# Attention and feed-forward block: a lead of nine rows, a column fold in two parts, and another order of the transfers

## What was changed

The lead of the row pass goes from ten rows to nine, so each row falls one block later against the blocks of the head. Eight of the 16 rows are nine blocks wide, the others eight; one of the wide ones is now row 14 and not row 6, and the wait for the copied maxima stands at row 14. The fold is done in two parts, the upper eight column blocks and the lower eight, spread over the rows 3, 4 and 5 of the next head; before, all sixteen were folded at row 5. The queue issues the store of the last head ahead of the first transpose, and the sums, reciprocals and projection loads ahead of the second and third transpose and of the maxima; before, they came behind the maxima. ScalarE copies the maxima behind the second Exp of block 13 and not behind the first.

```diff
--- before.py
+++ after.py
@@ -31,10 +31,10 @@
 XS = 256.0
 HTOP = 2.0 ** 14
 
-AHEAD = 10
+AHEAD = 9
 MAX_AT = 13
-FOLD_AT = 5
-WIDE = (0, 1, 2, 3, 4, 5, 6, 15)
+FOLD_AT = (3, 4, 5)
+WIDE = (0, 1, 2, 3, 4, 5, 14, 15)
 WARM = 16
 
 
@@ -361,7 +361,7 @@
 
             n = NBLK * (a - 1) + i
             eng.wait_ge(s_r, NA + n)
-            if i == WIDE[-1]:
+            if i == WIDE[-2]:
                 eng.wait_ge(s_mc, a)
             pieces = []
             for j in range(2):
@@ -562,8 +562,8 @@
                 j0, j1 = ((SPAN, SPAN + NCH), (SPAN + NCH, NBLK), (0, SPAN))[n]
                 s0 = (j0 + SPAN * (a % 2)) % NBLK
                 sp.wait_ge(s_cw, NBLK * (a - 1) + (SPAN + NCH - 2, NBLK - 2, NBLK)[n])
-                if n == 0:
-                    wait(sp, s_ft, 4 * (a - 1))
+                if n != 1:
+                    wait(sp, s_ft, 8 * (a - 1) - (4 if n == 0 else 0))
                 sp.dma_start_transpose(col_t[:, j0:j1, :], planes[:, 1, s0:s0 + j1 - j0, :].rearrange("p s n -> p (s n)")).then_inc(s_ct[n], 16)
 
             def store_o(h):
@@ -615,19 +615,19 @@
                 if h + 2 < NH:
                     sp.wait_ge(s_b, NE * h)
                     load_head(h + 2, (h + 2) % ROT)
+                store_o(h - 1)
                 if h + 1 < NH:
                     columns_over(h + 1, 0)
-                store_o(h - 1)
-                if h + 1 < NH:
-                    columns_over(h + 1, 1)
-                    columns_over(h + 1, 2)
-                    max_rows_in(h + 1, (h + 1) % ROT)
                 if h in PIECE_AT:
                     sums_in(PIECE_AT[h])
                 if h - 2 in PIECE_AT:
                     recip_out(PIECE_AT[h - 2])
                 if h in PAIR_AT:
                     load_pair(PAIR_AT[h])
+                if h + 1 < NH:
+                    columns_over(h + 1, 1)
+                    columns_over(h + 1, 2)
+                    max_rows_in(h + 1, (h + 1) % ROT)
             sums_in(2)
             recip_out(2)
             h0 = H + HC
@@ -913,35 +913,52 @@
                 own = planes[:, 1, j0:j0 + b - 1, :]
                 dve.tensor_tensor(own, own, planes[:, 2:b + 1, slot(a, i), :], ALU.max).then_inc(s_cw, 1)
 
-            def halve(a, n, size):
-                wait(dve, s_ft, 4 * (a - 1) + n)
-                dve.tensor_tensor(col_t[:, :, 0:size], col_t[:, :, 0:size], col_t[:, :, size:2 * size], ALU.max).then_inc(s_ft, 1)
-
-            def fold(a):
-                halve(a, 1, P // 4)
-                halve(a, 2, P // 8)
-                dve.wait_ge(s_ft, 4 * (a - 1) + 3)
-                dve.tensor_reduce(col_max[:, :], col_t[:, :, 0:P // 8], AX.X, ALU.max, negate=True).then_inc(s_ft, 1)
-                dve.wait_ge(s_ft, 4 * a)
+            def halve(a, part, n):
+
+                size = P >> (n + 1)
+                if n == 0:
+                    for c in ((0, 1), (2,))[part]:
+                        dve.wait_ge(s_ct[c], 16 * a)
+                else:
+                    dve.wait_ge(s_ft, 8 * (a - 1) + 4 * part + n)
+                t = col_t[:, (SPAN, 0)[part]:(NBLK, SPAN)[part], :]
+                dve.tensor_tensor(t[:, :, 0:size], t[:, :, 0:size], t[:, :, size:2 * size], ALU.max).then_inc(s_ft, 1)
+
+            def across(a, part):
+                halve(a, part, 2)
+                dve.wait_ge(s_ft, 8 * (a - 1) + 4 * part + 3)
+                j0, j1 = ((SPAN, NBLK), (0, SPAN))[part]
+                dve.tensor_reduce(col_max[:, j0:j1], col_t[:, j0:j1, 0:P // 8], AX.X, ALU.max, negate=True).then_inc(s_ft, 1)
+
+            def both(a):
+                dve.wait_ge(s_ft, 8 * a)
                 dve.wait_ge(s_r, NA + NBLK * a)
                 dve.wait_ge(s_mp, 2 * a)
                 dve.scalar_tensor_tensor(out=neg_max[:, :], in0=row_max[:, a % 2, :], scalar=-1.0, in1=col_max[:, :],
                                          op0=ALU.mult, op1=ALU.min).then_inc(s_m, 1)
 
+            def fold(a, n):
+                if n == 0:
+                    halve(a, 0, 0)
+                    halve(a, 0, 1)
+                elif n == 1:
+                    across(a, 0)
+                else:
+                    halve(a, 1, 0)
+                    halve(a, 1, 1)
+                    across(a, 1)
+                    both(a)
+
             def between(a, i):
 
                 if i == 0 and a > 1:
                     columns_step(a - 1, NBLK - 1)
                 if i == 1 and a > 1:
                     columns_round(a - 1)
-                if i == FOLD_AT and a > 1:
-                    for n in range(3):
-                        dve.wait_ge(s_ct[n], 16 * (a - 1))
-                    halve(a - 1, 0, P // 2)
                 if i > 1:
                     columns_step(a, i - 1)
-                if i == FOLD_AT and a > 1:
-                    fold(a - 1)
+                if i in FOLD_AT and a > 1:
+                    fold(a - 1, FOLD_AT.index(i))
 
             stats_of(0)
             reach_of_q()
@@ -1008,10 +1025,8 @@
                     recip(0 if a < H + HC else 1)
             columns_step(NH - 1, NBLK - 1)
             columns_round(NH - 1)
-            for n in range(3):
-                dve.wait_ge(s_ct[n], 16 * (NH - 1))
-            halve(NH - 1, 0, P // 2)
-            fold(NH - 1)
+            for n in range(len(FOLD_AT)):
+                fold(NH - 1, n)
 
             def add_y(n, lasts):
                 r = resid[:, 2 * n:2 * n + 2, :]
@@ -1151,7 +1166,7 @@
                         if x == 0 and not (first and kb < 2):
                             act.wait_ge(s_pv, NBLK * h + kb - 1)
                         act.activation(prob[kb % 2][:, x * W:(x + 1) * W], pb[x], ACT.Exp, scale=exp_scale).then_inc(s_e, 1)
-                        if x == 0 and kb == MAX_AT and not last:
+                        if x and kb == MAX_AT and not last:
                             copy_max(h + 1)
                         if x and kb == 0 and not first:
                             evacuate(h - 1)
```

## The program it belongs to

```
xn  = layernorm(x)
z   = layernorm(xn, g, b)
q, k, v = split(z @ w_in.T + b_in);  k = q
attn = softmax(q @ q.T / sqrt(16));  o = attn @ v
ffn = gelu(xn @ ternary(W1).T + b1) @ ternary(W2).T + b2
out = x + (o @ w_out.T + b_out) + ffn
```

## Baseline

| what | value |
|---|---|
| median of 3 runs | 1434.01 us (1431.64 to 1439.67) |
| the profiled execution | 1433.03 us, span 1431.2 us |
| PE busy | 1242.5 us, 87% |
| DVE busy | 1167.1 us, 82% |
| ACT busy | 1119.0 us, 78% |
| granted TensorE clock, mean | 0.956 of full speed |
| Exp (ACT L1153) | 1024 of 1028 ns |
| row pass (DVE L897) | 496 of 1290 ns, and 83 ns for each accumulator read |
| column steps (DVE L906) | 465 of 606 ns |
| fold, halvings (DVE L918) | 93 of 466 ns |

### Profiler output for the unedited kernel

One profiled execution on the slowest core, in us unless ns is written; L12 is line 12 of the kernel. 1 busy time (PEld: TensorE's weight loads), 2 busy tenths in 40 slices (PEclk: granted clock), 3 DMA queues, 4 the chain that ended last, 5 costly groups with the idle time before them and its releaser, 6 DMA issues.

```text
span 1431.2 us, 24369 instructions
## 1 busy us (share of the span) xinstructions
PE 1242.5 (87%) x9136; PEld 395.0 (28%) x9136; DVE 1167.1 (82%) x2050; ACT 1119.0 (78%) x1260; POOL 122.8 (9%) x215
## 2 busy tenths in 40 slices
PE   7899985999999989889898889897977799888988
PEld 4666542222222222122222222221211122221234
DVE  7868789889988989789889889888877788887543
ACT  6564640889989999889889889887877788987954
POOL 2000005100000000000000000002102200002200
PEclk9999997899999999999999999999989899999999
DMA  6012000034446443444434444345543444445131
GB/s 233 16 39 73 30 16 0 16 46 51 51 46 52 48 48 48 42 44 48 45 46 48 56 46 49 46 49 73 59 66 48 61 46 48 47 46 74 53 117 64
DMA packets 94968, 76.46 MB, mean 53 GB/s; under 512 B 72664, under 2 KB 78200, under 8 KB 94594
## 3 DMA queue, kind: packets, MB, share of 16 engines
q1 hardware_dynamic: 94274, 73.26, 35.9%
q10 hardware_dynamic: 576, 1.65, 0.3%
HBM read 41.29 MB, written 16.77 MB: 41 GB/s over the span
## 4 chain that ended last, share of the span: by engine, by line
PE 33%; DMA 22%; DVE 20%; issue 18%; ACT 4%; SPq 2%; DVEq 1%; POOL 0%; ACTq 0%; POOLq 0%
DMA columns_t<-score_arena 15%; PE ps L399 10%; PE ps L411 6%; DMA qry<-q_parts 6%; DVE score_arena L906 6%; DVE score_arena L897 5%; PE ps L378 4%; PE ps L1173 3%; DVE columns_t L918 3%; PE ps L1242 3%; ACT w L1153 2%; PE ps L1188 2%; DVE part_max L879 2%; PE ps L483 2%; PE ps L464 1%
## 5 line engine op out<-in xcount | busy, mean ns | idle before, releaser
L1153 ACT ACTIVATE w<-ps 128x1024 f32<-128x1024 f32 x1024 | 981.2, 1028 | 143.7 <-PE ps L411 113.2
L897 DVE TENSOR_SCALAR_CACHE_REDUCE score_arena<-ps 128x1152 f16<-128x1152 f32 (+1 forms) x496 | 640.1, 1290 | 154.8 <-PE ps L378 92.0
L399 PE MATMUL ps<-w,v_ones 128*32 128x512 f32 x3968 | 550.0, 626 | 5.6 <-ACT o_evacuated L1135 5.6
L411 PE MATMUL ps<-qry,key 50*128 50x512 f16 x1984 | 407.0, 397 | 7.1 <-ACT w L1153 1.1
L378 PE MATMUL ps<-qry,key 48*128 48x512 f16 x1426 | 214.0, 338 | 134.8 <-DVE score_arena L897 75.5
L906 DVE TENSOR_TENSOR score_arena<-score_arena 128x768 f16<-128x768 f16 (+1 forms) x465 | 281.6, 606 | 0.1
L411 PEld LDWEIGHTS ps<-qry,key 50*128 50x128 f16 x1984 | 112.1, 94 | 527.5 <-ACT w L1153 433.9
L378 PEld LDWEIGHTS ps<-qry,key 48*128 48x128 f16 x1426 | 71.5, 95 | 217.3 <-DVE score_arena L897 133.4
L399 PEld LDWEIGHTS ps<-w,v_ones 128*32 128x32 f32 x3968 | 80.6, 109 | 130.5 <-issue 129.5
L675 POOL COPY v_ones<-v_all 128x128 f32<-128x128 f32 x64 | 25.6, 401 | 756.6 <-PE ps L399 756.6
L1173 PE MATMUL ps<-score_arena,w 128*128 128x256 f16 x512 | 60.0, 273 | 6.2 <-DVE w L873 6.2
(11 more groups left out here) (149 smaller groups left out, 594.3 us busy)
## 6 DMA issues: line engine op xcount, KB each, us to landing
key<-q_parts SPq DMA_DIRECT2D x64, 128.0 KB
qry<-q_parts SPq DMA_DIRECT2D x64, 128.0 KB
o_heads<-o_evacuated SPq DMA_DIRECT2D x31, 256.0 KB, 9.6
resid<-in_x SPq DMA_DIRECT2D x8, 512.0 KB, 14.1
q_parts<-score_arena SPq DMA_DIRECT2D x16, 256.0 KB, 2.5
key<-q_parts SPq DMA_DIRECT2D x64, 64.0 KB
qry<-q_parts SPq DMA_DIRECT2D x64, 64.0 KB
out<-resid SPq DMA_DIRECT2D x7, 512.0 KB, 2.7
```

What stands on the lines that cost most here:

```text
L399: mm = eng.matmul(pv[32 * c:32 * c + 2 * D, :], vst[:, kb, :], prob[kb % 2][:, c * BANK:(c + 1) * BANK], start=(kb == 0), stop=(kb == NBLK ...
L411: mm = eng.matmul(pb[x][:, j * BANK:(j + 1) * BANK], key[v][r:r + KROWS, kb * P:(kb + 1) * P], qry[v][r:r + KROWS, c * BANK:(c + 1) * BANK ...
L897: dve.tensor_scalar(planes[:, 0:w, slot(a, i), :], pr[:, 0:w * P].rearrange("p (b n) -> p b n", n=P), 1.0 / SHIFT, None, ALU.mult, ALU.max ...
L1153: act.activation(prob[kb % 2][:, x * W:(x + 1) * W], pb[x], ACT.Exp, scale=exp_scale).then_inc(s_e, 1)
```

## Expected

No single engine was taken to set the pace: VectorE and ScalarE nearly fill a head, with stalls shared by all three engines. Lead 24 plus projection order 21 minus split fold 9 gave 36 us less: 1398 us, range 1376 to 1422.

## Timing with the edit

Change in run time: -1.5%.

The changed kernel takes 1413.53 us, the median of 4 runs (1411.57 to 1419.17), against 1436.84 us for the kernel before on the same chips (1431.64 to 1439.88). The ratio is 0.9848, with a 95% interval of 0.9802 to 0.9893: about 22 us faster. The profiled execution took 1411.57 us, its span is 1409.7 us.

The account below looks back on a forecast made before the run.

Parts of the forecast that it names:

- The main cause: Transfer queue: projection loads no longer ahead of the head's loads give back 3 to 4 us in six heads, 21 us.
- the term for the lead of nine rows: Row 0 of the row pass: loads and first transpose get one more block, 1 us in 24 heads, 24 us.
- The move of the copy: ScalarE, block 13: copy behind the second Exp hides about as much wait as the later fold adds; no gain taken.
- the later fold: Fold ends in block 12, not 11, so TensorE stands at the transpose of the maxima for some 1.5 us.
- The split fold: VectorE: four more instructions, an estimated 0.3 us a head, 9 us lost over 30 heads.
- The prediction's rival: Later fold costs 2 us in 30 heads, projection loads move their wait to transposes; about 1460 us; chance slower 0.10.
- 33 us of work on VectorE and 32 us on ScalarE: Attention part: work VectorE and ScalarE hold in a head of some 35 us, the rest being a few stalls.

## Review

### Why the prediction was right, and which of its terms were not

The measured 1413.5 us lie in the range of 1376 to 1422 us, and it is faster as forecast. The point of 1398 us was too low: 36 us were forecast against 22 us measured by the ratio of 0.9848.

**The main cause was in the sum, and of about its size.** The main cause is the order on the transfer queue: projection loads no longer stand ahead of the next head's loads and first column transpose. The prediction gave this 21 us over six heads. With these loads put back behind the maxima, and all else as changed, the kernel took 1430.67 us, 0.9955 of before and not 0.9848: about 15 of the 22 us. In the trace a head with projection loads goes from 41.3 to 37.5 us, and the waits of 5.9 us on TensorE, 6.0 us on ScalarE and 7.0 us on VectorE at row 0 disappear. A second run agrees on the place of the gain. With ten rows of lead and the store behind the first transpose, but projection loads, fold and copy as changed, the five heads around the first loads took 182.8 us against 201.2 us before, and 19 ordinary heads 661.7 us against 662.9 us. A part of what that long stop costs comes behind it: TensorE's clock was granted at 0.50 after the 5.89 us and at 1.00 some 5 us later. The Trainium skill, "DMA: Bandwidth & Descriptors", section "Queues, rings and completion order", says that each DMA engine takes the descriptors of a queue in ring order; the trace fits this: with the four projection transfers issued first, row 0 waited 5.89 us for q parts issued behind them.

**The step that failed is the term for the lead of nine rows.** It was put at 1 us in each of 24 heads, 24 us. With the store kept behind the first transpose, going from ten to nine rows took the kernel from 1416.02 to 1405.14 us, 11 us. The wait at row 0 did go, as said: between the kernels before and after, from 400 to 850 us, TensorE's 14.7 us for q parts fell to none and VectorE's 21.9 us for transposes to 1.9 us. But these are the same stop seen on two engines. And most of it came back in the same head: TensorE now stands 1.9 us at the transpose of the maxima (58.0 us in 30 heads; 1.5 us were forecast), where with ten rows of lead and the fold in parts it did not wait at all. In the traces with the store behind, an ordinary head at full clock went from 34.6 to 33.9 us on the mean with the ninth row. But the clock fell in 9 of 19 heads instead of 2, each time around that new stop, so that 19 heads together went only from 661.7 to 659.6 us. Between the kernels before and after, ordinary heads at full clock did not get shorter at all (33.9 and 34.0 us).

**The move of the copy hides nothing.** The prediction said that the copy of the maxima behind the second Exp would hide about as much of ScalarE's wait as the later fold adds. With the copy put back behind the first Exp the kernel took 1411.71 us (0.9845 of before), the same within the noise. ScalarE's idle time is 2.03 us in both, as one wait or as 1.11 and 0.92 us: the next pair of scores follows the transpose of the maxima on TensorE. So the move set nothing against the later fold. How much of the 13 us that the lead's term had too many goes back to this is not shown.

**The split fold was priced wrong on both sides.** The cost was put at 0.3 us a head and 9 us in all. VectorE's extra time is 0.62 us a head (75.5 against 56.4 us over 31 heads), but with the fold in one part the kernel took 1413.60 us, 0.9840 of before, the same within the noise. The shorter part behind row 5 has the maxima ready some 0.5 us earlier (TensorE's wait is 1.93 and not 2.41 us). In a head at full clock that does not pay: such heads are 0.4 us longer with the split fold. What offsets it in the traces is the clock, which fell in 6 of 19 heads with the split fold and in 13 of 19 with the fold in one part, each time around that wait. These counts are of one trace each; the mean clocks of four executions each (0.961 to 0.967 and 0.950 to 0.955) go the same way.

**The store was not priced at all.** It now goes ahead of the first transpose. With ten rows of lead this is worth more than anything in the sum: 1451.19 us with the store ahead (1.0095 of before), 1416.02 us with it behind (0.9894), 29 us by the ratios. It also means that, with the store ahead, taking the ninth row away cost 35 us (1.0095 against 0.9848), more than putting the projection loads back did; moving the store behind gave 29 of them back. VectorE's wait for transposes is 2.8 us a head in the one and 1.6 us in the other. With nine rows the first transpose has another block to land, that wait is 1.9 us in 13 heads, and the kernel with the store behind (1405.14 us, 0.9821) is at most slightly faster than the changed one (0.9848); the intervals overlap. So nine rows of lead are what makes the new place of the store bearable.

Added up by ratios: projection order, fold and copy with ten rows 0.9894 (15 us), the ninth row down to 0.9821 (10 us more), the store ahead back up to 0.9848 (4 us lost, not settled). The prediction's rival had projection loads only move their wait to the last transposes, and the later fold cost 2 us a head, about 1460 us (its own terms, 60 lost and 24 gained, give 1470 us). It fell by the time. Waits for transposes cost VectorE at most 1.0 us at a time after the change. TensorE's stop of 1.9 us came about as the rival said, but ScalarE's idle time at the maxima did not grow (2.33 us before, 2.03 us after). A part of the moved wait may be left: in the six heads with projection loads VectorE stops for 11.4 us in all, and the profile doesn't say for what.

The prediction's 33 us of work on VectorE and 32 us on ScalarE in a head are high: the engines were busy for 30.6 and 31.1 us of an ordinary head of 34.0 us before. No term of its sum rests on this.

### What to carry to other kernels

On a shared queue, look at what is issued just ahead of the transfer that the next stage needs first: moving bulk loads that no one needs soon behind it was worth 15 us here, and putting a store of 256 KB ahead of it cost 29 us where there was no slack. One stop appears as a wait on several engines, so count it once, and follow the chain of the same head to its next fixed meeting point before taking a removed wait as gained: most of the one removed at row 0 reappeared at the transpose of the maxima. Look at the granted clock of the heads before pricing a stop of TensorE: here a stop of 1.9 us was followed by a stretch at 0.50 of full speed in some heads and not in others, which moved a head by 1 to 3 us. Moving an instruction past a wait helps only if what stands behind it isn't released by the same event.

### What the runs showed that was not expected

The same transfers took very different DMA time. On the queue that carries nearly all of them, 94274 packets and 73.26 MB in each kernel, they took 35.9% of the 16 engines' span before and 30.3% in the changed kernel. With the projection loads put back it was 28.4%, in a kernel some 15 us slower than the changed one, and with ten rows and the store behind the first transpose 36.8%. So this share does not follow the kernel's time; what sets it stays open.

In the changed kernel's six heads with projection loads VectorE stops before row 15 for 1.7 to 2.2 us, in two of them together with ScalarE, and the profile names no queue or engine as the releaser ("remote"). The timeline of the changed kernel:

```profile
1032.74 1.94 ACT L1168 ACTIVATE w<-ps 128x1024 f32<-128x1024 f32 x2 [2.28 <-remote]
1032.78 1.36 DVE L897 TENSOR_SCALAR_CACHE_REDUCE score_arena<-ps 128x1152 f16<-128x1152 f32 x1 [2.15 <-remote]
```

Both engines go on when the queue's issuer comes free from a projection load that took it 5.34 us to issue (from 1027.39 us). The kernel with nine rows and the store behind the first transpose has no such stop, and its four heads between evacuations took 36.1, 37.3, 38.0 and 35.1 us, 146.5 us against 152.0 us. What the engines wait for there stays open.
